# Storing finished rows behind the last load, on SyncE's queue, in a two-layer graph kernel

**Profiler page.** One profiled execution on the slowest core, in us unless ns is written; L12 is line 12 of the kernel. 1 busy time (PEld: TensorE's weight loads), 2 busy tenths in 40 slices (PEclk: granted clock), 3 DMA queues, 4 the chain that ended last, 5 costly groups with the idle time before them and its releaser, 6 DMA issues.

```text
span 941.9 us, 10555 instructions
## 1 busy us (share of the span) xinstructions
PE 898.6 (95%) x4224; PEld 301.8 (32%) x4224; DVE 287.2 (30%) x1056; ACT 52.2 (6%) x136; POOL 57.4 (6%) x50
## 2 busy tenths in 40 slices
PE   5579999999999999999999999999999999999994
PEld 1113333333333333333333333333333333333331
DVE  1136463422314130303131130403104030057565
ACT  0001010000000000000000000000000000002332
POOL 0000000000000000000000000000000000003232
PEclk9999999999999999999999999999999999999998
DMA  9999999999999999997979899898998999999993
GB/s 380 418 422 421 422 421 416 421 422 422 419 421 422 421 414 421 347 424 257 422 274 400 347 336 373 323 422 344 372 358 303 424 347 354 310 402 420 421 421 134
DMA packets 52319, 358.35 MB, mean 380 GB/s; under 512 B 6320, under 2 KB 8368, under 8 KB 9392
## 3 DMA queue, kind: packets, MB, share of 16 engines
q1 hardware_dynamic: 49536, 355.59, 93.5%
q10 hardware_dynamic: 2736, 2.10, 0.7%
HBM read 355.57 MB, written 2.10 MB: 380 GB/s over the span
## 4 chain that ended last, share of the span: by engine, by line
PE 85%; DMA 12%; SPq 2%; DVE 1%; issue 0%; POOL 0%; ACT 0%; DVEq 0%
PE sums_both L697 38%; PE sums_part L660 19%; PE sums_first L651 19%; DMA ring<-adj_dram 12%; PE sums_part L651 3%; PE sums_part L679 3%; PE sums_both L679 3%; SPq L339 1%; SPq L335 0%; PE sums_first L741 0%; PE sums_both L741 0%; PE sums_both L736 0%; POOL rooted L379 0%; POOL rooted L360 0%; DVE rows_in L603 0%
## 5 line engine op out<-in xcount | busy, mean ns | idle before, releaser
L697 PE MATMUL sums_both<-ring,feats 128*64 128x512 f32 x1696 | 370.2, 592 | 0.7 <-DMA ring<-adj_dram 0.7
L651 PE MATMUL sums_first<-ring,feats 128*64 128x512 f32 x1088 | 245.9, 598 | 27.7 <-DMA ring<-adj_dram 27.7
L697 PEld LDWEIGHTS sums_both<-ring,feats 128*64 128x64 f32 x1696 | 122.8, 137 | 242.3 <-issue 239.3
L660 PE MATMUL sums_part<-ring,feats 128*64 128x512 f32 x816 | 183.1, 593 | 1.0 <-issue 1.0
L651 PEld LDWEIGHTS sums_first<-ring,feats 128*64 128x64 f32 x1088 | 77.0, 138 | 190.0 <-issue 141.0
L487 DVE TENSOR_TENSOR row_saved<-sums_both,row_saved 64x512 f32<-64x512 f32 x15 | 10.2, 682 | 350.7 <-ACT row_saved L421 350.7
L660 PEld LDWEIGHTS sums_part<-ring,feats 128*64 128x64 f32 x816 | 59.3, 137 | 115.3 <-issue 114.7
L370 POOL TENSOR_TENSOR rooted<-base,power 128x8 f32<-128x8 f32 x16 | 27.8, 1736 | 801.1 <-DVE base L513 801.1
L552 DVE TENSOR_TENSOR rows_in<-sums_part,rows_in 128x512 f32<-128x512 f32 x36 | 24.9, 692 | 134.3 <-PE sums_part L660 134.2
L651 PE MATMUL sums_part<-ring,feats 128*64 128x512 f32 x240 | 55.9, 596 | 3.0 <-DMA ring<-adj_dram 3.0
L421 ACT COPY row_saved<-sums_first 64x512 f32<-64x512 f32 x16 | 9.3, 580 | 607.2 <-PE sums_first L651 607.2
(11 more groups left out here) (72 smaller groups left out, 246.6 us busy)
## 6 DMA issues: line engine op xcount, KB each, us to landing
ring<-adj_dram SPq DMA_DIRECT2D x331, 1024.0 KB, 12.9
rows_in<-xu_dram SPq DMA_DIRECT2D x8, 512.0 KB, 20.0
feats<-adj_dram SPq DMA_DIRECT2D x4, 1024.0 KB, 18.9
out_dram<-rows_in ACTq DMA_DIRECT2D x15, 128.0 KB, 7.5
out_dram<-rows_in SPq DMA_DIRECT2D x1, 96.0 KB, 1.9
selw<-selector_dram ACTq DMA_DIRECT2D x1, 32.0 KB, 6.7
selw<-weight_dram ACTq DMA_DIRECT2D x1, 32.0 KB, 10.3
bias_sb<-bias_dram ACTq DMA_DIRECT2D x1, 32.0 KB, 12.4
```

What stands on the lines that cost most here:

```text
L651: last = nc.tensor.matmul(bank[at:at + F], feats[:, which, c * TB + t, :], block_of(slot)[:, t, :], start=start and t < 2, stop=stop and t ...
L660: last = nc.tensor.matmul(bank[F * g:F * g + F], feats[:, 1, c * TB + t, :], block_of(slot)[:, t, :], start=start and t == 0, stop=stop an ...
L697: last = nc.tensor.matmul(sums_both[r % 2][layer * F:layer * F + F], feats[:, layer, c * TB + t, :], block_of(slot)[:, t, :], start=begin ...
```

**Timings so far.**

- time, median of 3: 941.54 us
- the profiled execution: 944.53 us, span 941.9 us
- TensorE matmul busy: 898.6 us (95%)
- VectorE / ScalarE / GpSimd busy: 287.2 / 52.2 / 57.4 us
- loaded / stored: 355.57 MB / 2.10 MB
- mean rate of the DMA engines: 380 GB/s over the span, 420 to 423 GB/s from 860 to 920 us
- first and last start of ScalarE's 15 row stores: 861.6 and 933.2 us
- last load: end of its issue, landing: 901.6, 927.9 us

**Reference program.**

```python
def layer0(x, adj, u):
    keep = (u >= 0.1).astype(x.dtype)
    return adj @ (x * keep / 0.9)

def layer1(x, adj, kernel, bias):
    support = adj @ expmap(x)          # expmap: tanh(norm) * x / (norm + 1e-8), norm of the row
    return logmap(support) @ kernel + bias   # logmap: arctanh(norm) * y / (norm + 1e-8)

x = layernorm(x + layer0(x, adj, u))
x = layernorm(x + layer1(x, adj, kernel, bias))
```

**Change tried.** The stores of all rows but the last group's are taken out of ScalarE's program. SyncE, which issues the loads, issues them after the last load, in the order in which the rows are finished, each when its row has been normalised. The last row is stored as before.

```diff
@@ sync (SyncE)
                 sp.dma_start(block_of(slot), adj[r, c]).then_inc(block_loaded[slot], 16)
+            done_rows = [r for rows in groups[:-1] for r in rows]
+            for n, r in enumerate(done_rows):
+                sp.wait_ge(out_ready, n + 1)
+                sp.dma_start(out[:, r * TB:(r + 1) * TB, :], x_row(r)).then_inc(out_stored, 16)
             tiles = slice(final * TB + BY_ACT, final * TB + TB)
             sp.wait_ge(final_halved, 1)
             sp.dma_start(out[:, tiles, :], x_of(tiles)).then_inc(out_stored, 16)
@@ scalar (ScalarE), normalise
                     last.then_inc(out_ready, 1)
-                for g, r in enumerate(groups[k]):
-                    act.wait_ge(out_ready, rows_before(k) + g + 1)
-                    act.dma_start(out[:, r * TB:(r + 1) * TB, :], x_row(r)).then_inc(out_stored, 16)
```

**After the run.** About level: a run takes 0.3% less time than it did.

The kernel takes 939.01 us after the change (median of 9 runs, 938.57 to 939.89) against 941.72 us before (9 runs, 941.08 to 942.10): a ratio of 0.997, 95% interval 0.9962 to 0.9978, that is 2.7 us faster, 2.1 to 3.6 us by the interval. The prediction said 938.1 us, in a range of 937.2 to 940.0 us.

What follows compares the result with a forecast made beforehand. Late loads on full DMA engines were taken to make TensorE wait at the end, with TensorE itself the bound after the change. 941.5 - 3.7 (TensorE) + 0.3 (VectorE) = 938.1 us, 8 times in 10 between 937.2 and 940.0 us.

Steps and rivals of the forecast that it cites:

- The last load lands 4.6 us sooner, near 923.3 us: DMA engines at the end: twelve stores of 0.38 us moved behind the loads let the last load land 4.6 us sooner.
- TensorE can't use all of it: TensorE's last blocks: of the loads' 4.6 us, it gains only 3.7 us, as ten unbroken blocks take 1.78 us each.
- TensorE, and no load, then sets the end: End of the kernel: after its 3.7 us gain TensorE's unbroken computing, not the landing of a load, sets the end.
- TensorE wins 3.7 us: TensorE's last block: it starts at 924.2 us instead of 927.96 us, 3.7 us sooner.
- VectorE's slack is nearly used up, 0.3 us is lost: VectorE before the last accumulation: its 3.0 us idle nearly goes, row 4's finish moving only about 0.7 us; 0.3 us off.
- The stores drain under the last arithmetic, and none stands before the final one: Deferred stores: 14 x 0.38 us drain from 923 to about 929 us under the last arithmetic, none ahead of the final store.
- The way to a slower end: stores that each pay their landing in turn: Stores in one queue: without overlap, some 2 us each, 14 run until about 951 us, kernel about 952 us; slower 0.05.

**Why the prediction was right on the time, and which terms were too large.**

The main cause. Before the change, twelve of the 128 KB stores were issued while the last megabytes of the matrix were being loaded, on DMA engines that were full (418 to 426 GB/s in each window from 836 to 916 us). They made the last loads late, TensorE waited for them, and everything behind it, some 12 us of arithmetic in a chain, ended late. Queued behind the last load, the same stores do not hold it up: it landed 28.2 us after its issue, as it did with no row stores at all. Some of them share the DMA engines with the end of that load (the first had landed by 919.0 us, the load at 922.2 us), and the rest run under the last arithmetic. The number that shows it: the gain of 2.7 us vanishes when the stores among the loads are put back beside the deferred ones (942.44 us, ratio 1.0008, 0.9999 to 1.0017), and stays when only ScalarE's issue instructions are put back, with 256 bytes each (938.88 us, ratio 0.9973, 0.9962 to 0.9984). It is the stores' traffic among the loads, not the engine time for issuing it; the tiny transfers had fewer packets as well as fewer bytes, so the runs do not tell these two apart. The Trainium skill, page "DMA: Bandwidth & Descriptors", section "Issuing engines are not separate DMA queues", states that DMAs run on the same 16 DMA engines and interleave whichever engine started them. The trace agrees: with stores from a second queue among the loads the total was 423 GB/s from 896 to 908 us in the kernel before, as good as the 421 GB/s with loads alone in the run without row stores.

Point by point:

- *The last load lands 4.6 us sooner, near 923.3 us.* Too large for an ordinary execution. There the landing moved from 924.6 us (a second profile of the kernel before, of an execution of 941.28 us) to 922.2 us after the change, by 2.4 us, and to 920.7 us in the run without any row store, by 3.9 us. The first profile of the kernel before, on which the forecast rested, had the landing at 927.9 us. That the forecast landing came within about 1 us is partly luck: it took too large a step from too late a start.
- *TensorE can't use all of it.* Right. In the profile after the change it computes its last five blocks without a pause, in 8.80 us, and in the run without row stores it is still computing more than 3 us after the last load has landed. With the first eight rows alone moved, the median is already 939.00 us, that of the whole change. That TensorE, and no load, then sets the end held only in part: in the profile after the change the finish of row 4 on VectorE ends last, 0.2 us behind TensorE, and in one execution with all the stores deferred and ScalarE's tiny issues put back TensorE still waited 0.5 us for the last load.
- *TensorE wins 3.7 us.* This term was too large: 2.3 us. The 3.7 us came from a trace whose execution had taken 944.53 us, 3.0 us above the timed median, while the sum was taken off the median of 941.54 us. In an execution of 941.28 us TensorE waited 1.8 us for loads, not 3.0 us, and its last block ended only 2.3 us later than after the change. The forecast gain of 3.4 us was therefore larger than the 2.7 us measured, though the time, 939.0 us, fell within the range. That the profiled execution's time stood 3.0 us above the others could be read before the forecast.
- *VectorE's slack is nearly used up, 0.3 us is lost.* About right: it starts the last accumulation 0.2 us after TensorE's last block, with no idle time before it.
- *The stores drain under the last arithmetic, and none stands before the final one.* Right. The last of them is issued at 928.0 us and lands 1.8 us later, the final store is issued at 934.17 us; from row 4's finish step to the end the kernel takes 22.03 us with the deferred stores and 22.06 us with no row stores at all.
- *The way to a slower end: stores that each pay their landing in turn.* It did not come to pass. The fifteen stores have landed by 930 us, when stores that run one after another would have needed until 951 us.

What stays open: why the landing of the last load differs by up to 3 us between executions of one kernel (927.9 and 924.6 us before the change). The traces show that it does, not why. Nor was it tried whether the same stores, issued by SyncE among the loads, would cost what they cost on ScalarE's queue.

**What to carry to other kernels.**

Where the DMA engines are full and loads decide when the last arithmetic can begin, stores among the last loads delay that arithmetic; hold them back until the last load has been issued if a tail of arithmetic is left to hide them. Here that won less than the stores' transfer time, because the engine behind the loads had less waiting to lose (1.8 us of waits and 2.3 us in all, against some 4.6 us of stores), so read that engine's waits first. And compare the time of the profiled execution with the timed median before taking waits from a trace: a trace of a late run promises more than the change can give.

**What the runs showed of the hardware that was not expected.**

- The kernels with the stores among the loads spread more than those without. On one chip the kernel before ran from 940.75 to 942.77 us (17 runs), the one without row stores from 938.29 to 938.59 us (5 runs). A likely reason, not shown, is that the jitter of the last loads does not reach the end where TensorE is not waiting for them.
- An issue can hold its engine for microseconds when loads are outstanding ahead of it on the same queue. ScalarE's row stores, in a queue of their own, took 0.34 us each to issue; behind the loads on SyncE's queue they took 2.1 us in the median and up to 6.3 us, and 0.33 us again at 923.8 and 928.0 us, when the loads had landed (duration min/median/max in ns, first and last start):

```profile
L407 ACTq DMA_DIRECT2D out_dram<-rows_in x15: 338/338/354, 861.6 to 933.2; - x15
```

```profile
L343 SPq DMA_DIRECT2D out_dram<-rows_in x15: 332/2119/6290, 896.2 to 928.0; - x15
```

  The first row is of the kernel before, the second of after. It cost nothing, as SyncE had no other work left.
- The DMA engines run out of work over some microseconds, not all at once. In the second profile of the kernel before, their mean busy share falls to 0.75 from 920 to 922 us and 0.13 from 922 to 924 us (second figure from the right), and the last load, which TensorE's last block waits for, lands only at 924.6 us:

```profile
918.00:920.00 2.00, 1.60 (x10) 0.44 (x8) 1.90 (x19) 0.00 (x0) 0.00 (x0) 1.00 1.00 408
920.00:922.00 2.00, 1.36 (x8) 0.19 (x4) 1.76 (x15) 0.20 (x1) 1.70 (x2) 1.00 0.75 306
922.00:924.00 2.00, 1.79 (x8) 0.48 (x8) 1.86 (x14) 1.83 (x6) 0.13 (x1) 1.00 0.13 52
```
